# Tile 2's transposes moved behind layer 1 of tile 0, and its row writes behind tile 1's s loads

## What was changed

On TensorE the transposes of tile 2 leave their place inside layer 1 of tile 0 and stand behind it. On ScalarE the copies of tile 2 go behind tile 0's last evacuation, where the code of all later tiles has them. In the queue the write of tile 2's rows goes behind the loads of `s_tiles` for tile 1, where it stood ahead of them. Nothing is computed otherwise.

```diff
-FIRST_HOOK, SECOND_HOOK = 0, 1
+FIRST_HOOK = 0
...
             load_x(1, 1, L1_ODD.units)
             load_t(1, 0)
+            load_s(1, 0, 0, L1_ODD)
             write_x(2)
-            load_s(1, 0, 0, L1_ODD)
...
             layer0_even(0)
-            layer1_odd(0, hook=lambda: next_x(2, 0, 16 * (POOLED + F)), hook_at=SECOND_HOOK)
+            layer1_odd(0)
+            next_x(2, 0, 16 * (POOLED + F))
             layer0_odd(1)
...
-            def tile(i, staged=False):
-
-                if not staged:
-                    next_x(i + 1)
+            def tile(i):
+
+                next_x(i + 1)
                 highs1(i, L1_EVEN, slice(0, AHEAD))
...
             move_sums0(0)
-            staged_at = AHEAD * (SECOND_HOOK + 2)
-            highs1(0, L1_ODD, slice(AHEAD, staged_at))
-            next_x(2)
-            highs1(0, L1_ODD, slice(staged_at, None))
+            highs1(0, L1_ODD, slice(AHEAD, None))
             evacuate1(0, L1_ODD, 1)
-            tile(1, staged=True)
+            tile(1)
```

## What the kernel has to compute

```python
def _cin_layer(h, h0, W, b):
    z = jnp.einsum('bhd,bmd->bhmd', h, h0)
    z = z.reshape(z.shape[0], -1, z.shape[-1])
    y = jnp.einsum('oc,bcd->bod', W, z) + b[None, :, None]
    return jax.nn.relu(y)
# B, F, D = 2048, 39, 16; L0 = L1 = 128; H1 = 64
y0 = _cin_layer(e, e, W0, b0)
next_hidden, direct0 = (y0[:, :H1, :], y0[:, H1:, :])
direct1 = _cin_layer(next_hidden, e, W1, b1)
z = jnp.sum(jnp.concatenate([direct0, direct1], axis=1), axis=-1)
h = jnp.concatenate([z, dense_ctx], axis=1)
h = jnp.maximum(h @ W_top1 + b_top1, 0.0)
h = jnp.maximum(h @ W_top2 + b_top2, 0.0)
y = h @ W_top3
```

## The kernel as it stood

| | |
|---|---|
| time, median of 3 runs | 1501.68 us (1500.89 to 1501.96) |
| profiled execution | 1498.65 us, its span 1496.8 us |
| TensorE matmul busy | 1444.0 us, 96% of the span |
| VectorE busy | 1408.3 us, 94% |
| GpSimd busy | 937.3 us, 63% |
| ScalarE busy | 552.6 us, 37% |
| granted TensorE clock | 0.99 |

### Profiler output for the unedited kernel

The page is one execution under the profiler, slowest core; times in us unless marked ns, Lnnn a source line. Parts: engine busy times, 40 slices in busy tenths (PEclk is TensorE's granted clock), DMA queues, the critical chain, the costliest instruction groups (busy, mean ns, idle before and its releaser), DMA issues.

```text
span 1496.8 us, 15889 instructions
## 1 busy us (share of the span) xinstructions
PE 1444.0 (96%) x4750; PEld 817.0 (55%) x4750; DVE 1408.3 (94%) x1026; ACT 552.6 (37%) x462; POOL 937.3 (63%) x624
## 2 busy tenths in 40 slices
PE   6699899999999999999999999999999999999899
PEld 4254455555555555555555555555555555555567
DVE  7298899999999999999999999999999999999973
ACT  2133333343343333433433334334333343434345
POOL 7788888888888888885868687786868500000000
PEclk9899999999999999999999999999999999999999
DMA  3888977887868797887878787886878877674400
GB/s 110 196 199 195 219 164 190 200 199 174 203 172 191 174 208 187 198 191 170 198 170 196 183 206 184 185 204 167 196 169 196 195 195 196 167 201 109 124 1 1
DMA packets 109896, 261.43 MB, mean 175 GB/s; under 512 B 21605, under 2 KB 47669, under 8 KB 109849
## 3 DMA queue, kind: packets, MB, share of 16 engines
q1 hardware_dynamic: 88806, 254.72, 67.9%
q0 software_dynamic: 19840, 5.30, 5.2%
q10 hardware_dynamic: 1220, 1.03, 0.3%
HBM read 185.64 MB, written 8.21 MB: 130 GB/s over the span
## 4 chain that ended last, share of the span: by engine, by line
DVE 40%; PE 22%; issue 22%; SPq 7%; DMA 7%; ACT 2%; DVEq 1%; ACTq 0%
DVE unit_ring L1082 26%; PE ps L634 12%; DVE low_ring L1124 9%; PE ps L644 6%; DMA s_tiles<-x_rows 4%; SPq L488 2%; DVE feat_a L1182 2%; SPq L499 1%; SPq L452 1%; SPq L455 1%; ACT high_ring L916 1%; DVE direct_sums L1175 1%; DMA x_rows<-x_stage 1%; PE ps L768 1%; DVE s_tiles L1212 1%
## 5 line engine op out<-in xcount | busy, mean ns | idle before, releaser
L550 POOL DMA_INDIRECT emb<-in_tbl,ids_ring x605 | 928.1, 1534 | 194.8 <-issue 184.3
L634 PE MATMUL ps<-unit_ring,w_sb 128*128 128x512 f32 (+1 forms) x2048 | 928.9, 595 | 15.6 <-DVE unit_ring L1082 13.5
L1082 DVE TENSOR_TENSOR unit_ring<-s_tiles,t_tiles 128x1024 f32<-128x1024 f32 (+1 forms) x512 | 739.2, 1482 | 16.2 <-DMA t_tiles<-hidden 13.8
L634 PEld LDWEIGHTS ps<-unit_ring,w_sb 128*128 128x128 f32 (+1 forms) x2048 | 384.8, 190 | 416.7 <-issue 369.9
L916 ACT ACTIVATE high_ring<-unit_ring 128x1536 fp32r<-128x1536 f32 (+1 forms) x256 | 325.2, 1272 | 528.4 <-DVE unit_ring L1082 521.8
L1124 DVE TENSOR_TENSOR low_ring<-unit_ring,high_ring 128x1536 fp32r<-128x1536 f32 (+1 forms) x256 | 379.3, 1482 | 6.1 <-ACT high_ring L916 6.1
L644 PE MATMUL ps<-high_ring,w_high 128*128 128x512 f32 x640 | 353.8, 553 | 1.9 <-DVE low_ring L1124 1.9
L644 PE MATMUL ps<-low_ring,w_high 128*128 128x512 f32 x640 | 252.3, 394 | 0.0
L644 PE MATMUL ps<-high_ring,w_low 128*128 128x512 f32 x640 | 249.6, 390 | 0.0
L1082 DVE TENSOR_TENSOR unit_ring<-x_tiles 127x1536 f32<-127x1536 f32 (+1 forms) x139 | 210.5, 1576 | 19.3 <-DMA x_tiles<-x_rows 19.3
L644 PEld LDWEIGHTS ps<-high_ring,w_high 128*128 128x128 f32 x640 | 120.6, 188 | 80.1 <-issue 60.5
(11 more groups left out here) (75 smaller groups left out, 305.3 us busy)
## 6 DMA issues: line engine op xcount, KB each, us to landing
s_tiles<-x_rows SPq DMA_DIRECT2D x160, 512.0 KB, 9.2
x_tiles<-x_rows SPq DMA_DIRECT2D x155, 468.0 KB
t_tiles<-hidden SPq DMA_DIRECT2D x128, 512.0 KB, 10.1
emb<-in_tbl,ids_ring POOLq DMA_INDIRECT x605
left_tiles<-x_rows SPq DMA_DIRECT2D x120, 64.0 KB
x_tiles<-x_rows SPq DMA_DIRECT2D x150, 40.0 KB
x_rows<-x_stage SPq DMA_DIRECT2D x15, 256.0 KB
x_rows<-x_stage SPq DMA_DIRECT2D x15, 192.0 KB
```

The lines of the kernel that those rows point to most:

```text
L550: nc.gpsimd.indirect_dma_start(out=emb[i % EMBS][:, f * D:(f + 1) * D], out_offset=None, in_=tables[f], in_offset=bass.IndirectOffsetOnAxi ...
L634: mm = nc.tensor.matmul(acc[:, q * BANK:(q + 1) * BANK], weights[0:rows, order.index(pair), :], unit_ring[0:rows, slot, n * len(banks) + a ...
L1082: nc.vector.tensor_tensor(out[:, 0:len(unit) * len(banks), :], operand(left, [a for a, _ in unit]), operand(right, [b for _, b in unit]), ...
```

## Measured

Change in run time: -0.51%.

The kernel after the change takes 1493.09 us (median of 5 runs, 1491.89 to 1495.64) against 1501.68 us (5 runs, 1500.48 to 1502.38). The ratio on record, which is not the quotient of these two medians (0.9943), is 0.9949 with a 95% interval of 0.9937 to 0.9961; of 1501.68 us that is a gain of 5.9 to 9.5 us. Its profiled execution took 1492.45 us, the span being 1490.6 us; that is 6.2 us less than before in both.

What follows compares the result with a forecast made beforehand. VectorE was taken to set the pace where the change acts. Its waits of 3.54, 1.06, 1.11 and 0.77 us, 6.48 us together, off 1501.68 us gave 1495.2 us; predicted was 1495.3 us, between 1493.6 and 1498.0.

Steps and rivals of the forecast that it cites:

- four idle times of VectorE: Tile 0's layer 1: 3.54 and 1.06 us waiting for late high parts, 1.11 and 0.77 us while TensorE holds ring slots.
- The sum: VectorE's idle time in tile 0's layer 1, 6.48 us, was expected back whole from 1501.68 us.
- the step from idle time to end: Behind 182 us VectorE has hardly a gap and sets the pace, so all 6.48 us were expected off the total time.
- The route: In tile 0's layer 1 copies wait for transposes, high parts queue behind copies; VectorE idles 3.54 and 1.06 us for them.
- The price at the new place: Behind layer 1 tile 2's transposes were to cost TensorE the same 1.30 us, but with no wait.
- the forecast's example of the new place: Two tiles' work later, by its count, transposes stand between tiles and VectorE runs without idle time from x products into layer 1.
- The way to the other side: Earlier s loads slow tile 2's last gathers; TensorE waits behind layer 1, VectorE loses slightly more: 1503 us; no separate chance given.
- the margin of over 3 us: Tile 2's gathers had landed by 160.38 us, over 3 us before TensorE would reach the transposes behind layer 1.

## Afterwards

### Why the forecast was right, and what it missed

**The cause.** The forecast named TensorE's wait of 6.42 us at tile 2's transposes, inside layer 1 of tile 0, as the source of four idle times of VectorE (3.54, 1.06, 1.11 and 0.77 us, 6.48 us in all). It is the main cause, and it was shown by taking the wait away and hardly anything else: with six of tile 2's 39 gathers left out and everything else in its old place the kernel took 1494.63 us instead of 1500.95 us, the four idle times being gone, against 1493.09 us with the change. With the transposes left inside the layer and the rest of the change made, the kernel took 1501.14 us, TensorE waiting 7.60 us and VectorE 8.70 us.

**The sum.** The start of a run scatters: VectorE began tile 0's last layer 1 between 128.09 and 131.08 us in the six traces (before, after, and four kernels with one part changed). So the reading goes from that start to VectorE's reduction of tile 0's features, and from there to the same reduction of the last tile:

| kernel | VectorE's start to reduction, us | over the changed kernel | VectorE's listed waits between them | reduction to last reduction |
|---|---|---|---|---|
| before | 196.96 - 128.09 = 68.87 | 6.88 | 6.48 | 1251.74 |
| after | 190.78 - 128.79 = 61.99 | 0 | 0 | 1251.70 |
| queue order alone | 198.97 - 131.05 = 67.92 | 5.93 | 5.51 | 1251.67 |
| new place, old queue order | 208.24 - 131.08 = 77.16 | 15.17 | 15.08 | 1251.77 |
| six gathers left out | 192.03 - 129.40 = 62.63 | 0.64 | 0.55 | 1251.68 |
| copies moved, transposes inside | 199.24 - 128.24 = 71.00 | 9.01 | 8.70 | 1251.69 |

What the stretch takes longer is what VectorE waits in it. Each wait costs some 0.1 us more than the idle time in brackets (0.09 us with one wait, 0.31 us with three, 0.40 and 0.42 us with four), because instructions that run on without a wait overlap a little in the timeline: one of 1.23 us from 163.52 us is followed at 164.66 us. The last column is the same within 0.1 us in all six: behind the stretch VectorE takes the same time whatever was changed, and the loss goes to the end whole. So the step from idle time to end was right.

**The size.** The forecast was 1495.3 us, between 1493.6 and 1498.0 us. The median of the five runs, 1493.09 us, lies 0.5 us below that range; by the ratio of the runs, 0.9949 of 1501.68 us is 1494.0 us, inside it. The traces give 6.88 us for the change and the runs 5.9 to 9.5 us, so the 6.48 us were right in size. The medians stand 8.59 us apart, and no trace shows the other 1.7 us as a part of the change: the five runs after it spread over 3.75 us, and twenty runs of the kernel before went from 1498.21 to 1502.54 us, where the three known ahead of the forecast lay within 1.07 us. In the six profiled executions the scatter is in the start alone, since the time less the start and the stretch is 1301.6 to 1301.7 us in each. That it can be 3 us was to be seen ahead: the execution in whose trace the 6.48 us were read took 1498.65 us, 3.0 us less than the median from which they were subtracted.

**The route.** The forecast had the high parts come late because they stood behind ScalarE's copies. That is what the row said, and it is only half of it. With the copies out of their way VectorE's 3.54 and 1.06 us became one wait of 6.83 us, for a last high part that waited 9.19 us for TensorE to use the room it shares. The sum held because TensorE's standstill is behind either route.

**The price at the new place.** The forecast let the transposes cost 1.30 us as before. They took 0.71 us: the granted clock around them was 0.56 before (160 to 164 us) and 1.00 after (164 to 168 us). In the two other kernels in which TensorE waited ahead of them (4.82 and 7.60 us) they took 1.30 us again, and with six gathers left out, in their old place but without the wait, 0.71 us. The lower price was to be read ahead: the forecast's example of the new place, one tile later (255.27 us against 168.09 us) and not two as it says, has the transposes at 259.51 us, with no wait and in 0.71 us. Counted from VectorE's start, TensorE came to tile 1's layer 0 at 174.91 - 128.09 = 46.82 us before and at 167.60 - 128.79 = 38.81 us after, 8.01 us sooner: 6.42 us of wait, about 0.6 us of the transposes, and about 1 us of the step behind them (4.11 us before, 3.11 us at the full clock). Some 1.1 us of it never reached VectorE, whose stretch became 6.88 us shorter.

**The move in the queue.** The forecast mentioned that tile 1's s loads would start earlier and gave it no part. It is half of the change: by itself it gives nothing (ratio 1.0002, 0.9993 to 1.0012), but without it the new place costs more than it brings. With the row write left ahead of the s loads the kernel took 1508.79 us, since the queue stood at the write until the copies ended, and VectorE waited 15.08 us for the loads.

**The way to the other side.** The forecast feared that the earlier loads would slow the last gathers until TensorE waited at the new place as well. TensorE reached the transposes at 167.06 us and had no wait. The fear was not empty, though, and the margin of over 3 us that the forecast gave was not kept. GpSimd issued the last gather 3 us later than before (157.66 us against 154.69 us), 1.66 us of it from the first gather on, ahead of any of these loads. And the gathers landed later after their issue where the s loads were earlier: with the transposes inside the layer TensorE could start 5.69 us after the last issue in the kernel before, 8.63 us with the queue order alone changed, and 6.84 us with the copies moved behind the layer as well (one trace each). From these figures I estimate that the gathers had landed by 164.5 to 166.3 us after the change, 0.8 to 2.6 us before TensorE came to them.

### What to carry to other kernels

Where an engine works in order, put work that waits for a slow producer at a point that the engine reaches after the producer is done; here a few microseconds later were enough, and the same work in its old place cost nothing once its data was there. When such work moves, look for whatever stands behind its result in another queue: the row write had to move too, or the s loads would have waited for it. Compare traces between two instructions of the engine that sets the pace, not from the start of the run, when the start scatters as much as the change is worth.

### What was not expected of the hardware

The wait cost TensorE more than its own length, because the clock fell in it. The first fence is of the kernel before, the second of the kernel after: busy time by stretch (us, length, then busy us and count of TensorE's matmuls and weight loads, VectorE, ScalarE and GpSimd, then granted clock, DMA share, GB/s):

```profile
150.00:160.00 10.00, 3.96 (x14) 2.26 (x12) 9.92 (x10) 2.12 (x2) 8.48 (x7) 0.83 0.91 217
160.00:164.00 4.00, 3.62 (x10) 2.32 (x10) 0.48 (x1) 1.71 (x3) 3.09 (x4) 0.56 0.43 128
164.00:168.00 4.00, 4.00 (x14) 2.45 (x13) 2.94 (x3) 1.06 (x1) 3.39 (x3) 1.00 0.95 239
...
157.00:160.00 3.00, 0.00 (x0) 0.00 (x0) 2.99 (x3) 0.00 (x0) 2.40 (x2) 0.50 0.85 265
```

```profile
150.00:160.00 10.00, 10.00 (x33) 5.88 (x33) 9.94 (x11) 3.60 (x4) 8.78 (x6) 1.00 1.05 225
160.00:164.00 4.00, 4.00 (x15) 2.41 (x14) 4.00 (x4) 0.65 (x1) 3.39 (x3) 1.00 0.88 253
164.00:168.00 4.00, 4.00 (x17) 2.52 (x16) 4.00 (x4) 0.74 (x1) 3.39 (x3) 1.00 1.00 324
```

TensorE ran no matmul for 6.42 us, up to 160.38 us. From 157 to 160 us, inside that standstill, the granted clock was 0.50, the lower level of 1.2 GHz; from 160 to 164 us it was 0.56, mostly at that level, and from 164 to 168 us 1.00, the level of 2.4 GHz. A transpose took 418 ns behind the standstill against 273 ns at the full clock. That was some 1.6 us of TensorE on top of the wait, worked out above. The Trainium skill, "TensorE: Matmul & The Clock Gate", section "Part 1: The HAM clock gate", says of this that "the default state is throttled, and activity releases the throttle"; these stretches agree, 0.56 behind the standstill and 1.00 once the matmuls had run on.

How long an s load takes to land could not be read off one trace. Tile 1's five loads, in the kernel before, in the kernel after, and with the transposes moved but the row write still ahead of the loads:

```profile
DMA to landing us min/median/max: 5.4/7.0/10.3
DMA to landing us min/median/max: 8.0/13.4/19.1
DMA to landing us min/median/max: 9.5/10.9/15.0
```

They were issued within 3.26, 15.78 and 3.29 us. So going out together does not by itself make them land late: the loads spread over 15.78 us include the slowest, and VectorE did not wait for them there, while in the third kernel VectorE stood until 188.21 us. What sets these times is not shown.
